# A two-layer recurrent kernel: TensorE's program in a loop of two groups of steps, the other engines' programs straight

**Profile.** One profiled execution on the slowest core, in us unless ns is written; L12 is line 12 of the kernel. 1 busy time (PEld: TensorE's weight loads), 2 busy tenths in 40 slices (PEclk: granted clock), 3 DMA queues, 4 the chain that ended last, 5 costly groups with the idle time before them and its releaser, 6 DMA issues.

```text
span 630.9 us, 48609 instructions
## 1 busy us (share of the span) xinstructions
PE 488.7 (77%) x21286; PEld 416.2 (66%) x21286; DVE 448.3 (71%) x3111; ACT 366.2 (58%) x1795; POOL 69.1 (11%) x324
## 2 busy tenths in 40 slices
PE   7678877888778778777877877777777777777776
PEld 4667666767667667666766766666666666666664
DVE  5667767777767767776777777677667767666676
ACT  2556656656556556555656666556556556555563
POOL 1111111111011111111111111011010111111100
PEclk9999999999999999999999999999999999999999
DMA  8000000000000000000000000000000000000000
GB/s 278 30 7 9 10 7 8 10 8 9 8 7 10 8 7 10 8 7 9 10 7 9 9 7 9 10 7 9 9 8 9 9 7 10 7 9 9 7 9 7
DMA packets 11012, 9.94 MB, mean 16 GB/s; under 512 B 9632, under 2 KB 10416, under 8 KB 10416
## 3 DMA queue, kind: packets, MB, share of 16 engines
q1 hardware_dynamic: 10504, 6.83, 3.8%
q10 hardware_dynamic: 296, 0.01, 0.0%
HBM read 4.73 MB, written 2.10 MB: 11 GB/s over the span
## 4 chain that ended last, share of the span: by engine, by line
PE 45%; DVE 40%; issue 13%; DMA 1%; SPq 0%; ACT 0%
PE lstm_acc L426 40%; DVE gates L340 8%; DVE bank L325 7%; DVE o_z L330 6%; DVE terms L335 6%; DVE bank L340 6%; PE rnn_acc L426 5%; DVE lstm_z L325 5%; DVE lstm_h L351 3%; DMA lstm_wh<-lstm_wh_dram 1%; SPq L153 0%; DVE lstm_wh L315 0%; SPq L154 0%; SPq L155 0%; DVE rnn_z L310 0%
## 5 line engine op out<-in xcount | busy, mean ns | idle before, releaser
L426 PE MATMUL lstm_acc<-lstm_wh,lstm_h 128*8 128x96 f32 (+2 forms) x12288 | 299.6, 238 | 104.4 <-DVE lstm_h L351 80.2
L426 PEld LDWEIGHTS lstm_acc<-lstm_wh,lstm_h 128*8 128x8 f32 (+1 forms) x12288 | 243.1, 99 | 155.6 <-DVE lstm_h L351 117.5
L240 ACT ACTIVATE rnn_h<-rnn_z,rnn_b 128x8 f32<-128x8 f32 x512 | 126.0, 293 | 112.8 <-DVE rnn_z L310 112.8
L426 PE MATMUL rnn_acc<-rnn_wh,rnn_h 128*8 128x96 f32 (+3 forms) x4096 | 152.7, 247 | 15.3 <-issue 14.6
L325 DVE STREAM_TRANSPOSE bank<-lstm_acc 128x96 f32<-128x96 f32 x256 | 76.4, 298 | 98.7 <-PE lstm_acc L426 98.7
L426 PEld LDWEIGHTS rnn_acc<-rnn_wh,rnn_h 128*8 128x8 f32 (+3 forms) x4096 | 101.6, 100 | 24.6 <-issue 21.1
L184 POOL TENSOR_TENSOR x_in<-x_in,rnn_h 128x16 f32<-128x16 f32 x249 | 54.9, 220 | 530.1 <-ACT rnn_h L240 530.1
L426 PE MATMUL lstm_acc<-lstm_wx,x_in 128*32 128x96 f32 (+1 forms) x3072 | 93.3, 238 | 11.0 <-issue 10.9
L247 ACT ACTIVATE gates<-bank 128x24 f32<-128x24 f32 x256 | 48.7, 190 | 72.7 <-DVE bank L325 71.6
L426 PEld LDWEIGHTS lstm_acc<-lstm_wx,x_in 128*32 128x32 f32 x3072 | 77.7, 110 | 15.9 <-issue 15.2
L335 DVE SCALAR_TENSOR_TENSOR terms<-gates 128x16 f32<-128x16 f32 x512 | 86.0, 168 | 0.0
(11 more groups left out here) (35 smaller groups left out, 186.5 us busy)
## 6 DMA issues: line engine op xcount, KB each, us to landing
y_dram<-y_down SPq DMA_DIRECT2D x64, 32.0 KB, 1.5
x_down<-x_dram SPq DMA_DIRECT2D x1, 1888.0 KB, 10.2
lstm_wx<-lstm_wx_dram SPq DMA_DIRECT2D x1, 1024.0 KB, 7.5
lstm_wh<-lstm_wh_dram SPq DMA_DIRECT2D x1, 1024.0 KB, 9.2
rnn_wx<-rnn_wx_dram SPq DMA_DIRECT2D x1, 256.0 KB, 3.4
rnn_wh<-rnn_wh_dram SPq DMA_DIRECT2D x1, 256.0 KB, 3.2
x_down<-x_dram SPq DMA_DIRECT2D x1, 96.0 KB, 7.1
x_down<-x_dram SPq DMA_DIRECT2D x1, 64.0 KB, 2.1
```

The source lines that it names most:

```text
L240: nc.scalar.activation(rnn_h[:, (s + 1) % STEPS, k, cols(p + 1)], z[:, k, cols(p)], TANH, bias=rnn_b[:, k:k + 1]).then_inc(rnn_h_ready[k], 1)
L426: last = nc.tensor.matmul(acc[LANES * j:LANES * j + m, 0:moving.shape[-1]], stationary, moving, start=start, stop=True, skip_group_check=True,
```

**Starting point.**

| what | value |
|---|---|
| time, median of 3 runs | 632.67 us (628.59 to 635.5) |
| profiled execution, its own time | 632.73 us |
| span of its trace | 630.9 us |
| instructions in the span | 48,609 |
| TensorE, matmuls busy | 488.7 us (77%), x21286 |
| TensorE, weight loads busy | 416.2 us (66%), x21286 |
| VectorE busy | 448.3 us (71%) |
| ScalarE busy | 366.2 us (58%) |
| granted TensorE clock | 1.00 in the run |
| chain that ended last | PE 45%, DVE 40%, issue 13%, DMA 1% |

**Task.**

```python
def rnn_step(prev_h, xw):                  # xw = x_t @ Wx + b
    next_h = jnp.tanh(prev_h @ Wh + xw)
    return next_h, next_h

def lstm_step(carry, xz_t):                # xz_t = x1_t @ Wx + b
    prev_h, prev_c = carry
    ai, af, ao, ag = jnp.split(xz_t + prev_h @ Wh, 4, axis=1)
    i, f, o, g = sigmoid(ai), sigmoid(af), sigmoid(ao), tanh(ag)
    next_c = f * prev_c + i * g
    next_h = o * jnp.tanh(next_c)
    return (next_h, next_c), next_h

x = x + rnn(x, cond)                       # this is x1
x = x + lstm(x, cond)
```

**Modification.** TensorE's periods of the groups 0 to 59 are put into a hardware loop of 30 rounds, with two groups (8 steps) in its body; the last four groups stay written out. In the loop the group number is an expression of the loop register, so the values of TensorE's waits are worked out from it at run time. The programs of the other engines and all data are as they were.

```diff
 RNN_FIRST = -LEAD % PHASES
+LOOP_GROUPS = GROUPS - 2 * RING
...
             pe.wait_ge(lstm_wh_scaled, len(G_BLOCKS) * HALVES)
-            for g in range(GROUPS):
+            with pe.Fori(0, LOOP_GROUPS // RING) as n:
+                for r in range(RING):
+                    period(n * RING + r, r)
+            for g in range(LOOP_GROUPS, GROUPS):
                 period(g, g % RING, rnn_steps=T - LEAD - g * PHASES, next_lstm=g + 1 < GROUPS)
```

**Effect.** The edit saved 7.6% of the run time.

| | before | after |
|---|---|---|
| time, median | 631.78 us (628.59 to 635.5, 4 runs) | 583.51 us (582.57 to 586.4, 4 runs) |
| ratio, 95% interval | | 0.9242 (0.918 to 0.9303) |
| profiled execution, its own time | 632.73 us | 582.57 us |
| span of its trace | 630.9 us | 580.8 us |
| packets of TensorE's instruction queue (q8) | 166 | 16 |

The kernel is 48 us faster. The page of the kernel after first: the busy times, TensorE's instruction queue beside the other engines' (q14), and the shares of the chain that ended last.

What follows compares the result with a forecast made beforehand. TensorE and VectorE alternate in each LSTM step, with TensorE now and then held up by its own instruction fetch. 632.7 us less 48 for the gaps plus 8 for the loop gave 593 us, 8 in 10 between 562 and 715 us.

Steps and rivals of the forecast that it cites:

- the gaps are the ends of blocks that arrive late: TensorE's weight loads after "issue", 3.47 us apart: read as a 256-instruction block ending before its successor has arrived.
- the memory keeps a body of a little over five blocks: TensorE's loop body, 85 KB: if its instruction memory keeps it, nothing is fetched in 29 of 30 rounds.
- The 48 us saved: TensorE's matmul waits on "issue", 41.5 us in 500 us, scaled to 580 us for 240 of 256 steps.
- The 8 us allowed for the loop's own cost: TensorE's loop: some five register wait values a step and 29 ways back, priced by no row, add 8 us.
- The slower end: Memory keeps only two blocks: each of 29 ways back costs about 3.3 us more, about 725 us; chance of slower 0.37.

**Why the prediction was right, and which term was off.**

The forecast was 593 us, and the kernel took 583.51 us. The main cause of the measured outcome: TensorE's straight program, 2.72 MB, was fetched in 166 blocks of 16 KB, and a block often arrived after TensorE was through with the one before; the loop's body of about 85 KB stays in the instruction memory, so 16 blocks are fetched in all, and the waits of TensorE's matmuls for its own program, 41.5 us in 500 us before, are zero. The time fell from 631.78 to 583.51 us.

- **That the gaps are the ends of blocks that arrive late** was read off their distance, 3.47 us, which is near what 256 instructions last. It held. The trace before has the time of each packet of TensorE's instruction queue: each of the 88 waits of its matmuls on issue in 100 to 600 us ended 1.2 to 1.6 us after such a packet had come. The gaps that ended at 300.02 and 303.49 us, for instance, followed packets that had come at 298.58 and 301.95 us. 136 packets began in these 500 us, one every 3.68 us, while 256 of the 1,330 instructions of eight steps last 17.50 x 256 / 1,330 = 3.37 us without a gap. So the program was bound by the fetch for much of the run. In a straight program that leaves out one product (48 of a group's 332 matmul records), 256 instructions last 3.94 us by the same sum; 143 blocks were still fetched, and the 88 waits of the matmuls in 500 us became 19 in 450 us, at 593.44 us for the kernel.
- **That the memory keeps a body of a little over five blocks** was the open condition. It holds: the queue began no packet between 52.62 and 546.07 us. With a body of four groups, about 171 KB, it doesn't: 189 packets, and 722.5 us.
- **The 48 us saved**, taken from TensorE's waits on issue and scaled to the 240 steps in the loop, came out to the microsecond: 2.387 us a step before, 2.187 us after, 240 x 0.200 = 48.0 us. That it came so close is in part luck. The four times of the kernel before spread over 7 us, and step by step the waits do not count one for one: of 220 steps in the trace before, the 92 with such a wait had 0.47 us of it and took 0.39 us longer than 2.187 us, and the others took 0.07 us longer without one. With only half of the groups in the loop the kernel took 607.53 us, about half of the saving.
- **The 8 us allowed for the loop's own cost** is the term that was off, and the 593 us with it: it measured as nothing. Eight steps with a way back take 17.50 us, and the group that holds it takes 8.75 us as the other does. TensorE waits 0.5 to 0.8 us for the hidden state in each step, so the 22 instructions that a round has more have room there; that this is where they went is not shown.
- **The slower end**, a fetch on every way back, did not come. It was priced too low, at 3.3 us a way back (29 of which give 728 us, where the prediction has 725). The body of four groups shows a way back that must fetch: a gap of 4.1 to 4.6 us, then one or two steps at a granted clock of 0.50 with 0.8 us more each, and rounds that were 6.5 us longer on the whole than the same steps written out. 29 of these would have meant about 820 us by this estimate.

The Trainium skill, "Runtime: NRT & Kernel Launch", section "Instruction fetch mechanics", gives TensorE 128 KiB of instruction memory. The two bodies agree with this: 85 KB stay and 171 KB don't. The section also speaks of only two lines of 16 KiB, worked out there from 32 KiB, the size that it gives most engines. For TensorE that is contradicted by the body of 85 KB, over five blocks, that stays. The same section says that a taken branch outside the present window of two pages waits for a fetch, and that the crossing of a block is mostly hidden. The gaps of 4.1 to 4.6 us with the body of four groups agree with the first; the way back over five blocks with the body of two groups, which cost nothing, does not agree with a window of two. The second doesn't hold here, where the crossings took about 48 of 632 us.

What is left open: why a block takes 3.4 to 4.0 us to come. A packet itself took 0.9 to 1.4 us, and the next one began 1.0 to 1.8 us after TensorE had gone on from a gap. That fits a block that is asked for only when the one before it is entered, but no row shows the asking, nor what fills the 1.2 to 1.6 us between a packet's end and the end of the gap. Bodies between 85 and 171 KB were not tried.

**What to carry to other kernels.**

Compare the packets of an engine's instruction queue and the time between them with that engine's waits on "issue": when gaps come at the distance of one 16 KB block and end soon after a packet, the fetch of the program itself is the likely bottleneck. Here fewer instructions took away most of the gaps, and a loop whose body stays in the instruction memory all of them. Work out the size of the body first, since here twice the body turned 0.92 of the time into 1.14. Register arithmetic for waits cost nothing that shows here, where the engine waits for others in each step anyway.

**What the runs showed of the hardware.**

- A straight TensorE program of small matmuls (96 or 64 columns) can outrun its instruction fetch: one 16 KB block in about 3.4 to 4.0 us, while 256 instructions were executed in 3.37 us. Each of the 88 waits of its matmuls on issue ended 1.2 to 1.6 us after a packet of the instruction queue had come. The queue's packets took only 1.8% of the time of the 16 DMA engines, so the share of busy time gives no hint of it.
- A stop of 4.3 us in TensorE's work, 322.20 to 326.50 us with the body of four groups, was followed by a granted clock of 0.50 in the next 4 us. TensorE had been busy 0.12 us in the stop.
- A loop with a body of over 1,300 instructions (85 KB) and waits on register values fetched nothing over its rounds from 52.62 us on, and ran at 2.19 us a step; the step that took 2.18 us in straight code without a gap took 2.18 us in it too.
